# Integer weights loaded from ScalarE's queue, row maxima issued between row transfers, and the attention without its sixteen idle matmuls

## The diff under test

The load of `wi` moves from the sync engine's queue, where it followed all 40 row transfers, to ScalarE's, right behind the two row transfers of quad 1 that ScalarE issues. The transfers of the maxima of quad 1 are issued among the row transfers of quad 3, those of quad 2 behind them and ahead of the five late inputs. Ten idle matmuls (`warm_ctx`) and six (`warm_scores`) are left out of the attention; the eleven at the start remain. The other work keeps its order.

```diff
@@ -405,24 +405,31 @@
                 for t in (0, 2, 5, 4):
                     place(1, half, t)
             sp.wait_ge(s_mid, 2)
-            for n in (2, 3):
-                sp.wait_ge(s_preset[n], 2)
-                for half in range(2):
-                    for t in (0, 2, 5, 4, 1, 3):
-                        place(n, half, t)
-            sp.dma_start(wi[:, :, :], wi_in).then_inc(s_wi, 16)
+
+            def place_maxima(n, half):
+                sp.wait_ge(s_mr, misc_freed("max_t", n, half))
+                sp.dma_start(qk_all[HALF * half:HALF * half + 2, n, half, :, 1, :], max_rows[:, half, :]).then_inc(s_mdma[n][half], 16)
+
+            sp.wait_ge(s_preset[2], 2)
+            for half in range(2):
+                for t in (0, 2, 5, 4, 1, 3):
+                    place(2, half, t)
+            place_maxima(1, 0)
+            sp.wait_ge(s_preset[3], 2)
+            for t in (0, 2, 5, 4):
+                place(3, 0, t)
+            place_maxima(1, 1)
+            for t in (1, 3):
+                place(3, 0, t)
+            for t in (0, 2, 5, 4, 1, 3):
+                place(3, 1, t)
+            place_maxima(2, 0)
+            place_maxima(2, 1)
             sp.dma_start(wo[:, :], wo_in).then_inc(s_late, 16)
             sp.dma_start(u2[:, :, :], u2_in).then_inc(s_late, 16)
             sp.dma_start(v2[:, :], v2_in).then_inc(s_late, 16)
             sp.dma_start(b1[:, :], b1_in).then_inc(s_late, 16)
             sp.dma_start(b2[:, :], b2_in).then_inc(s_late, 16)
-
-            for n in range(QUADS):
-                if n not in DIRECT:
-                    for half in range(2):
-                        sp.wait_ge(s_mr, misc_freed("max_t", n, half))
-                        sp.dma_start(qk_all[HALF * half:HALF * half + 2, n, half, :, 1, :],
-                                     max_rows[:, half, :]).then_inc(s_mdma[n][half], 16)
 
             for i in range(BLK):
                 sp.wait_ge(s_norm[3], i + 1)
@@ -581,6 +588,9 @@
 
                 copy(w1[:, :], bank_ctx[:, :])._wait_ge(s_fold, 2).then_inc(s_folded, 1)
 
+            def load_wi():
+                act.dma_start(wi[:, :, :], wi_in).then_inc(s_wi, 16)
+
             def place(half):
                 if half == 0:
                     act.wait_ge(s_preset[1], 2)
@@ -657,7 +667,7 @@
             def silu(i):
                 gate = GATE[i % 2][:, 0:HID].rearrange("p (c n) -> p c n", c=HC)
                 nc.scalar.activation(sil[:, i, :, :], gate, ACT.Silu)._wait_ge(s_gate, i + 1).then_inc(s_sil, 1)
-            copy_w1(); place(0); place(1); copy_m4(); copy_spectral(3); copy_spectral(4); copy_max(0, 0)
+            copy_w1(); place(0); place(1); load_wi(); copy_m4(); copy_spectral(3); copy_spectral(4); copy_max(0, 0)
             copy_max(0, 1); exp(0); exp(1); exp(2); exp(3); copy_spectral(5); exp(4); copy_max(0, 2); copy_max(0, 3)
             exp(5); copy_spectral(6); exp(6); exp(7); exp(8); exp(9); copy_half(1, 0); copy_half(1, 1); exp(10)
             exp(11); exp(12); exp(13); exp(14); copy_half(2, 0); exp(15); exp(16); exp(17); exp(18); exp(19); exp(20)
@@ -975,18 +985,6 @@
                 if j == PV_ORDER[-1]:
                     last.then_inc(s_pv, 1)
 
-            def warm_ctx(n):
-
-                if n == 1:
-                    pe.wait_ge(s_folded, 2)
-                keep_warm(bank_ctx[:, :], 1)
-
-            def warm_scores(n):
-
-                if n == 0:
-                    pe.wait_ge(s_max, NTILES)
-                keep_warm(bank_s1[:, 0, :], 1)
-
             spectral(2)
             keep_warm(bank_s2[:, 1, :], WARM_ROWS)
 
@@ -1184,18 +1182,18 @@
                 last.then_inc(s_up, 1)
 
 
-            s1(0); s1(1); s1(2); spectral(3); s1(3); s1(4); s1(5); spectral(4); s1(6); warm_ctx(1); s1(7); warm_ctx(2)
-            max_t(0, 0); warm_ctx(3); s1(8); warm_ctx(4); s1(9); s2(0); s2(1); s2(2); spectral(5); s2(3); s1(10)
-            s1(11); s1(12); s2(4); max_t(0, 1); s1(13); warm_ctx(5); s1(14); s2(5); warm_ctx(6); spectral(6); s2(6)
-            s1(15); s2(7); s2(8); s1(16); s1(17); s2(9); s1(18); warm_ctx(7); s1(19); warm_ctx(8); warm_ctx(9)
-            warm_ctx(10); max_t(1, 0); pv(0, 0); s1(20); s1(21); pv(0, 1); s1(22); s1(23); s1(24); max_t(1, 1)
+            s1(0); s1(1); s1(2); spectral(3); s1(3); s1(4); s1(5); spectral(4); s1(6); s1(7); 
+            max_t(0, 0); s1(8); s1(9); s2(0); s2(1); s2(2); spectral(5); s2(3); s1(10)
+            s1(11); s1(12); s2(4); max_t(0, 1); s1(13); s1(14); s2(5); spectral(6); s2(6)
+            s1(15); s2(7); s2(8); s1(16); s1(17); s2(9); s1(18); s1(19); 
+            max_t(1, 0); pv(0, 0); s1(20); s1(21); pv(0, 1); s1(22); s1(23); s1(24); max_t(1, 1)
             pv(0, 3); s2(10); s1(25); s2(11); s2(12); s1(26); s2(13); pv(0, 2); s2(14); max_t(2, 0); s1(27); s1(28)
             s2(15); s2(16); s2(17); s1(29); ctx_t(0); s2(18); s2(19); s1(30); s1(31); s1(32); s2(20); s2(21); s2(22)
             max_t(2, 1); s2(23); s1(33); s1(34); s2(24); s1(35); spectral(7); pv(1, 0); pv(1, 1); max_t(3, 0)
             pv(1, 3); pv(1, 2); s2(25); s2(26); s2(27); s1(36); s1(37); s1(38); s2(28); s2(29); s1(39); s2(30)
-            pv(2, 0); pv(2, 1); pv(2, 3); max_t(3, 1); pv(2, 2); s2(31); s2(32); warm_scores(0); warm_scores(1)
-            ctx_t(1); s2(33); s2(34); warm_scores(2); warm_scores(3); s2(35); s2(36); warm_scores(4); s2(37)
-            warm_scores(5); s2(38); ctx_t(2); s2(39); pv(3, 0); pv(3, 1); pv(3, 3); pv(3, 2); power(0); residual(0, 0)
+            pv(2, 0); pv(2, 1); pv(2, 3); max_t(3, 1); pv(2, 2); s2(31); s2(32); 
+            ctx_t(1); s2(33); s2(34); s2(35); s2(36); s2(37)
+            s2(38); ctx_t(2); s2(39); pv(3, 0); pv(3, 1); pv(3, 3); pv(3, 2); power(0); residual(0, 0)
             residual(0, 1); residual(0, 2); residual(0, 3); last_ctx_t(0); last_ctx_t(1); power(1); ctx_back(0)
             ctx_back(1); power(2); branch(0, 0); branch(0, 1); branch(0, 2); branch(0, 3); power(3); transpose(0, 0)
             power(4); transpose(0, 1); hidden(0); hidden(1); transpose(0, 2); transpose(0, 3); residual(1, 0)
```

## The program it belongs to

```
def L0_attn(x, W_DKV, W_UK, W_UV, W_UQ, W_O):          # x: 512 x 128 per core, 16 heads of 8
    c_kv = x @ W_DKV                                    # latent of 32
    k, v, q = c_kv @ W_UK, c_kv @ W_UV, x @ W_UQ
    scores = einsum('bqhd,bkhd->bhqk', q, k) / sqrt(8)  # causal
    probs = softmax(where(causal, scores, -inf))
    return einsum('bhqk,bkhd->bqhd', probs, v).reshape(b, t, d) @ W_O

def L0_ffn(x, U1, V1, b1, U2, V2, b2):
    return gelu(x @ U1 @ V1 + b1) @ U2 @ V2 + b2

def L1_attn(x, W_A, W_B, W_C):     # each matrix divided by its largest singular value,
    xb = x @ B.T                   # found by 10 power iterations
    h_t = h_(t-1) @ A.T + xb_t     # over the 512 positions
    return h @ C.T

def L1_ffn(x, w_gate, w_up, w_down):   # int32 weights, times 1/127
    return (silu(x @ wg.T) * (x @ wu.T)) @ wd.T

for f in (L0_attn, L0_ffn, L1_attn, L1_ffn):
    x = layernorm(x + f(x))            # x: 8 x 512 x 128 f32
```

## Where the time went without the edit

| what | value |
|---|---|
| measured time, median of 3 runs | 111.55 us (111.06 to 111.99) |
| the profiled execution's own time | 112.0 us |
| its span, slowest core (cores 108.7 to 110.3) | 110.3 us |
| PE / DVE / ACT / POOL busy | 91.7 / 72.4 / 49.8 / 47.5 us |
| chain that ended last, sync engine's queue L390 | 23% of the span |
| PE busy and granted clock, 30 to 36 us | 4.29 of 6.00, 1.00 |
| PE busy and granted clock, 36 to 41.5 us | 0.41 of 5.50, 0.88 |
| PE busy and granted clock, 41.5 to 44 us | 0.00 of 2.50, 0.50 |
| PE busy and granted clock, 44 to 50 us | 5.95 of 6.00, 0.75 |
| PE busy and granted clock, 63 to 67 us | 4.00 of 4.00, 1.00 |
| ACT busy, 63 to 67 us | 3.57 of 4.00 |

### One profiled run, no edit

How to read it: one execution, slowest core, us unless ns; L and a number is a source line. 1 busy time by engine, 2 the same in 40 slices (tenths; PEclk the granted TensorE clock), 3 DMA queues, 4 the chain that set the end, 5 groups by cost and what they waited for, 6 DMA issues and landing times.

```text
span 110.3 us, 2276 instructions; the slowest of 8 cores (108.7 to 110.3 us)
## 1 busy us (share of the span) xinstructions
PE 91.7 (83%) x717; PEld 60.5 (55%) x717; DVE 72.4 (66%) x280; ACT 49.8 (45%) x118; POOL 47.5 (43%) x101
## 2 busy tenths in 40 slices
PE   4769799999949100999999899989998999999960
PEld 2137467664512000354443355778786898899950
DVE  4645709989968400379999687548445688886571
ACT  2306252298820100689939099463888510132300
POOL 6930299931998877008945300034031101033121
PEclk9999999999999975599999999999999999999999
DMA  2910152212222246000000000000000000000001
GB/s 30 230 49 0 24 120 71 61 31 51 53 52 50 48 114 199 6 3 1 1 0 6 0 3 0 6 0 0 0 0 0 6 0 0 0 0 6 24 27 48
DMA packets 3763, 3.63 MB, mean 33 GB/s; under 512 B 952, under 2 KB 3176, under 8 KB 3752
## 3 DMA queue, kind: packets, MB, share of 16 engines
q1 hardware_dynamic: 3176, 2.58, 9.0%
q10 hardware_dynamic: 448, 0.79, 3.0%
q0 software_dynamic: 128, 0.13, 0.6%
HBM read 1.64 MB, written 0.26 MB: 17 GB/s over the span
## 4 chain that ended last, share of the span: by engine, by line
PE 43%; SPq 26%; DVE 13%; DMA 7%; ACT 4%; issue 4%; POOL 1%; POOLq 1%
SPq L390 23%; DVE summed L706 7%; PE bank_s L1159 6%; DMA wq<-wq_in 4%; PE bank_s L949 4%; PE bank_ctx L967 4%; PE bank_s L1120 4%; PE bank_s L1169 3%; DMA qk_all<-max_rows 2%; PE bank_s L1076 2%; PE bank_s L850 2%; PE bank_misc L1159 2%; PE bank_misc L1105 2%; ACT parts L538 2%; PE bank_misc L1179 1%
## 5 line engine op out<-in xcount | busy, mean ns | idle before, releaser
L706 DVE CUSTOM_DVE_ANT_0 summed<-bank_s,fence 128x384 bf16<-128x384 f32 (+2 forms) x64 | 27.4, 485 | 13.6 <-PE bank_s L929 13.5
L603 ACT ACTIVATE probs<-bank_s 128x512 f32<-128x512 f32 x40 | 21.1, 603 | 14.4 <-PE bank_s L949 14.2
L522 POOL TENSOR_TENSOR rstd<-mv,minus_half 128x1 f32<-128x1 f32 x16 | 8.7, 550 | 37.7 <-DVE mv L785 37.4
L949 PE MATMUL bank_s<-qk_all 128*128 128x384 bf16 (+2 forms) x64 | 14.1, 317 | 5.8 <-DMA qk_all<-max_rows 5.7
L967 PE MATMUL bank_ctx<-probs,v_aug 128*9 128x512 f32 (+3 forms) x128 | 10.7, 437 | 3.6 <-POOL probs L513 3.6
L929 PE MATMUL bank_s<-qk_all 128*128 128x384 bf16 (+2 forms) x64 | 13.4, 308 | 0.1
L949 PEld LDWEIGHTS bank_s<-qk_all 128*128 128x128 bf16 x64 | 5.6, 103 | 12.2 <-issue 9.0
L513 POOL TENSOR_SCALAR_AFFINE_SELECT probs<-probs 128x512 f32<-128x512 f32 x12 | 7.4, 632 | 8.4 <-ACT probs L603 8.4
L788 DVE TENSOR_SCALAR xn<-bank_s,mv,rstd 128x128 f32<-128x128 f32 x16 | 6.5, 408 | 3.8 <-POOL rstd L522 3.6
L929 PEld LDWEIGHTS bank_s<-qk_all 128*128 128x128 bf16 x64 | 5.3, 100 | 5.7 <-DVE row_max L706 2.2
L1159 PE MATMUL bank_s<-h_sb,pw 128*128 128x128 f32 x42 | 7.9, 298 | 0.0
(11 more groups left out here) (176 smaller groups left out, 188.0 us busy)
## 6 DMA issues: line engine op xcount, KB each, us to landing
qk_all<-parts SPq DMA_DIRECT2D x40, 32.0 KB
wi<-wi_in SPq DMA_DIRECT2D x1, 576.0 KB, 4.4
wabc<-wabc_in ACTq DMA_DIRECT2D x1, 384.0 KB, 5.3
xT<-xT_in ACTq DMA_DIRECT2D x1, 256.0 KB, 3.6
out<-xn SPq DMA_DIRECT2D x4, 64.0 KB, 1.6
qk_all<-parts ACTq DMA_DIRECT2D x4, 32.0 KB
qk_all<-parts POOLq DMA_DIRECT2D x4, 32.0 KB, 2.3
w<-w_in SPq DMA_DIRECT2D x1, 80.0 KB, 5.0
```

The costliest lines, as they stand in the source:

```text
L522: nc.gpsimd.tensor_tensor(rstd[:, stage, i:i + 1], mv[:, stage, i, 1:2], minus_half[:, :], ALU.pow)._wait_ge(s_aggr[stage], i + 1).then_in ...
L603: nc.scalar.activation(dst, src, ACT.Exp, scale=SCALE)._wait_ge(s_s2, k + 1).then_inc(s_exp, 1)
L706: last = v.tensor_tensor_reduce(out=parts_of_tile(summed, k, tile)[b][3], in0=scores, in1=fence[:, SEQ - cols:SEQ], scale=1.0, scalar=MASK ...
L949: last = mm(dst, keys_of(n, h)[:, j * P:(j + 1) * P], queries_of(n, h)[:, j * P:SEQ], start=True, stop=not in_psum)
```

## A guess before measuring

Around 40 us the sync engine's queue was taken to bound the kernel. The sum was 111.55 - 5.7 - 0.2 - 0.3 + 0.3 = 105.65 us; predicted 105.6 us, between 104.0 and 107.6.

## On the chip

The edit saved 3.1% of the run time.

| | before | after |
|---|---|---|
| measured time, median | 111.63 us (111.06 to 111.99, 4 runs) | 108.25 us (107.77 to 108.35, 4 runs) |
| ratio to before | | 0.9691, 95% interval 0.9628 to 0.9753 |
| profiled execution: own time, span of its slowest core | 112.0, 110.3 us | 108.26, 106.5 us |
| mean span of its eight cores | 109.66 us | 104.35 us |
| mean span of the cores, in 17 further executions of the kernel before (median 111.66 us) and in 3 of the four of the changed kernel | 108.90 us | 104.53 us |

A forecast was written before the change was run, and what follows sets the result against it.

The forecast's parts named there:

- The mechanism: Around 40 us: maxima of quad 1 issued at about 31.4 instead of 41.57 us end the first s2 tile's DMA wait.
- the next floor: GpSimd, busy until 44.27 us, then waiting 5.74 us for the exponentials: a shift of 5.7 just fits, a larger one doesn't carry.
- the main term: First s2 tile needing the maxima of quad 1: starts near 38.3 us instead of 44.05, 5.7 us gained.
- The clock: Without idle matmuls, half clock from 57 to 72 us would add up to 8 us, about 113.5 us; held unlikely.
- a short drop after 36 us: A shorter clock drop after the gap at 36 us would cost 1 to 2 us.
- The 0.2 us for a full clock between 44 and 50 us: Gain from full granted clock there, 0.75 before; most swallowed by GpSimd's order, 0.2 us counted.
- The 0.3 us for six idle matmuls late in the attention: Six on the chain are 1.3 us; with ScalarE busy 3.57 of 4 us, at most 0.4 gained, 0.3 counted.
- The 0.3 us counted against the load of wi beside the early rows: Near 17 to 21 us, wi shares DMA engines with rows of quads 0 and 1, for which score tiles wait: 0.3 us lost.

## Review

### Why the prediction was wrong

**The mechanism held.** The forecast said that the time was bound by the maxima of quad 1, issued at 41.57 us behind all row transfers; that they would go out near 31.4 us; that the first s2 tile of quad 1, which waited for them, would then start near 38.3 us, held by GpSimd's mask; and that GpSimd's fixed order ahead of the masks of quad 1 would be the next floor. The first of them went out at 31.3 us in the mean of the eight cores, the tile started at 38.1 us (36.7 to 40.1; before 43.15), and the first mask of quad 1 moved from 49.6 to 44.1 us, by 5.5. It now starts 16.5 to 16.7 us after GpSimd takes the roots of the spectral norms, on every core: the floor is reached. With the maxima put back behind the rows and the late loads, the kernel took 0.9949 of the time before; with wi put back on the sync engine's queue instead, GpSimd waited 2.4 to 4.5 us for it and the profiled execution took 111.7 us, where the kernel before took 111.1 on that chip. With both moves kept and all sixteen idle matmuls put back, it took 0.9643. **The main cause of the 3.1% is that both were pulled forward: the maxima, which ended a wait of 3.7 to 6.0 us on TensorE, and wi, without which GpSimd would have turned that into a wait of its own.**

**The step that failed is the size of the main term: a shift of 5.7 us, read on one core of one execution, was taken whole off the median time of the slowest of eight.** In the mean of the cores the gain was 4.4 us (108.90 to 104.53 over executions of both kernels), and at the slowest core 3.5 (109.84 to 106.37); the medians differ by 3.4. Of the 5.9 us forecast, 1.5 were missing in the mean already, and 0.9 more at the slowest core.

*In the mean.* The profiled execution took 112.0 us, and its mean span (109.66) is 0.8 us above that of the other executions; the shift was read in it and subtracted from the median, 111.55. Core 0, on which it was read, was also late there: its maxima were issued at 41.57 us, where the mean of the eight cores is 40.8. In two other profiles with the old order of transfers (the kernel before without its idle matmuls, and with eight more at the start) that mean is 40.0 and 39.9, and the first mask of quad 1 starts at 48.8 and 48.9 us, 4.7 and 4.8 us later than the 44.1 of the changed kernel. The other 0.7 us are at least in part the clock, below.

*At the slowest core.* The old bottleneck was a queue that started at 9.9 to 11.1 us and issued most transfers 0.64 us apart. The chain of core 0 of the kernel before:

```profile
11.06 0.81 SPq L390
11.98 0.61 SPq L390
...
38.02 0.60 SPq L390
38.66 0.45 SPq L413
...
41.04 0.43 SPq L418
41.57 2.34 DMA qk_all<-max_rows
```

It gave all cores nearly the same end (108.7 to 110.3 us) and swallowed what went wrong before 40 us: with 1.5 us of delay put ahead of the first score tile of the kernel before, the time was 0.9995 of what it had been. The new bottleneck is a chain through every engine: first score tiles, then GpSimd's roots, scales and masks. Its start at the roots differed by 3.5 us between the cores (26.05 to 29.54), and each core's span was that start plus 76.1 to 77.8 us. With eight more idle matmuls at the start of the changed kernel, the roots came 0.92 us later and the spans 0.96 us longer in the mean. So the slowest core, which stood 0.9 us above the mean before, stands 1.8 above it now.

**Part of what the late cores were late by was visible before the change.** On core 7 of the kernel before, one of VectorE's small operations took 1.90 us, where it took 0.17 on the seven others; that core's roots started last, at 28.39 us, and its span was still the second shortest. The same operation took 1.56 us on core 7 of the changed kernel, whose clock never fell, and 1.85 us on core 5; these cores ended at 104.8 and 106.2 us, where core 3, without it, ended at 102.3. VectorE's timelines of core 7, before and after:

```profile
19.27 1.90 DVE L717 TENSOR_SCALAR neg_max<-row_max 128x8 bf16<-128x8 f32 x1
```
```profile
19.96 1.56 DVE L727 TENSOR_SCALAR neg_max<-row_max 128x8 bf16<-128x8 f32 x1
```

That would not have been enough. By an estimate from these profiles, a start at 28.39 us, the 76.8 us that follow in the mean, and the 1.7 us between the slowest span and the time (110.3 and 112.0) give 106.9 us, still 1.3 below the 108.25 measured.

The slowest core of the changed kernel, core 4, had its query weights at 6.50 us, when its first query matmul started (core 3: 4.78), and then a low clock early. Its windows (stretch, busy time and count of PE, PEld, DVE, ACT and POOL, granted clock, DMA share, GB/s):

```profile
12.00:16.00 4.00, 4.00 (x23) 2.94 (x22) 1.27 (x5) 1.17 (x4) 2.84 (x7) 0.83 0.35 72
16.00:20.00 4.00, 4.00 (x21) 2.27 (x19) 1.40 (x5) 0.95 (x2) 3.73 (x6) 0.74 0.57 156
```

The granted clock is the third number from the end: 0.83 and 0.74 for busy stretches, which the other seven cores ran at 1.00. The idle matmuls that were taken out come later than that, so this fall is not theirs. It is not peculiar to the changed kernel either: in the kernel before without its idle matmuls the clock fell in the same stretch on four cores (0, 3, 5 and 6), whose roots started at 28.95 to 30.1 us, and they ended at 108.2 to 110.1 us, since the queue still set the end. Why it falls there on some cores and not on others, the runs do not show.

**The clock was named as a risk and counted with nothing.** The forecast held a short drop after 36 us possible, at 1 to 2 us, and left it out of the sum. It held a fall unlikely, since before the change the clock had fallen only after more than 4 us of near idleness. That was read on core 0 alone. On core 5 of the same profile TensorE had been idle only since 34.5 us when its clock fell between 36 and 37 us, and the next stretch ran at 0.50 (the granted clock is again the third number from the end):

```profile
36.76 0.61 PE L967 MATMUL bank_ctx<-probs,v_aug 128*9 128x128 f32 x8 [2.23 <-POOL probs L513]
```
```profile
36.00:37.00 1.00, 0.24 (x8) 0.13 (x8) 0.00 (x0) 0.00 (x0) 1.00 (x3) 0.81 0.16 41
37.00:38.00 1.00, 0.38 (x8) 0.00 (x0) 0.00 (x0) 0.00 (x0) 0.90 (x3) 0.50 0.25 61
```

In the changed kernel the drop came on six of eight cores between 32 and 44 us. The two without it ended 76.1 us after the start of their roots, the six with it 76.7 to 77.8 us. Where it came behind the work ahead of the second maxima of quad 1, it cost little, since GpSimd was the bound. Where it came on top of that work, the maxima were copied late, and the sync engine's queue, in which eight row transfers and the maxima of quad 2 stand behind them, passed the delay on: 1.4 to 1.6 us of idle TensorE on cores 4, 5 and 6. With the idle matmuls put back and the moved transfers kept, the kernel took 107.56 us, 0.6 less than without them; the intervals of the two ratios (0.9585 to 0.9701 and 0.9628 to 0.9753) overlap, so that this difference is the clock's is likely and not shown. In the kernel before, leaving them out alone gave 0.9962 (0.992 to 1.0005).

The two levels can be read off the matmuls themselves: 128x512 tiles start 0.22 us apart at a granted clock of 1.00 (2.4 GHz) and 0.43 us apart at 0.50 (1.2 GHz). The Trainium skill (TensorE: Matmul & The Clock Gate, Part 1) gives 215.7 and 426.7 ns start to start for 512 columns; the traces agree.

**The small terms.** The 0.2 us for a full clock between 44 and 50 us are of the size of what the traces hold: the first mask of quad 1 moved 0.4 us more than the tile. The 0.3 us for six idle matmuls late in the attention did not show: from that mask to the end it is 60.1 us before, 60.2 after and 60.4 with all idle matmuls put back, in the mean of the cores. That they had been filling time in which TensorE waits for ScalarE would explain it and was not tried. The 0.3 us counted against the load of wi beside the early rows did not show either: no score tile waited for rows, and on undisturbed cores the time from the first s1 to the first s2 tile was 5.7 to 5.9 us, in the changed kernel and the same with only the idle matmuls left out, where wi came late. The load landed in 4.0 to 5.3 us from ScalarE's queue and in 3.7 to 4.6 us from the sync engine's. The Trainium skill (Trainium Kernel Development and Optimization, Key Constraints) says that DMAs issued from several engines' queues run on the same 16 DMA engines and that using several saves only issue time; here the load took no less time than before (4.5 us in the mean of the cores, against 4.1), and what the other queue bought was its place in an order.

### What to carry to other kernels

When a fixed, steady chain (a queue that issues transfers one after the other) bounds all cores, it hides their differences. Before a gain from shortening it is taken off the time of the slowest core, look at every core's arrival where the next chain begins, in the profile of before: the gain is from the old common end to the latest of them, not to that of the core shown. One profile understates the latest: it was 28.4 us here before the change, 29.5 after it, and 30.1 in the profile of the kernel before without its idle matmuls. And a shift read in a profiled execution belongs to that execution's time, not to the median. Last, a transfer that waits inside an in-order queue puts everything behind it at the mercy of its producer's worst case.

### What the runs showed of the hardware that was not expected

- A VectorE operation on 128x8 elements that takes 0.17 us took 1.90 us on one core of the kernel before, and 1.85 and 1.56 us on two of the changed kernel. It came with wi loaded late as well as early; the cause was not tried.
- GpSimd's power of 3x21 elements takes 3.73 us, where one of 3x1 elements takes 0.57: this one operation is 3.5% of the span, and after the change it lies on the chain.
- Of the sixteen cores of the two profiles with 14 instead of 6 idle matmuls at the start, none had a granted clock under 1.00 before 32 us, and none had the long VectorE operation near 19 us. Of the 48 cores of the six profiles with six, 15 had the one and 14 the other, unevenly: of eight cores each, the kernel before had none under 1.00, the changed kernel one, and the kernel before without its sixteen later idle matmuls five. The runs do not show how much of that is chance.
